# Graph attention over a sparse matrix: two units of a layer interleaved, and edges coded by run and distance in the scan

### What is the reference?

```python
h = jnp.maximum(_layernorm(x, axis=-1), 0.0)
x = x + _L0_gnn_ref(h, adj, W0, a0)      # and three more layers of this form

def _L0_gnn_ref(x, adj, W, a):
    h = x @ W
    s_src, s_dst = h @ a[:F_out, 0], h @ a[F_out:, 0]
    e = leaky_relu(s_src[:, None] + s_dst[None, :])
    e = jnp.where(adj > 0, e, NEG_INF)
    return softmax(e, axis=1) @ h
# Layer 1: the same with another slope. Layer 3: four heads of 32 features, then elu.
# Layer 2: weights of att below 1e-4 become zero, the rest are multiplied by the
# number of valid edges, and elu(h + h_prime) is returned.
```

### Which lines change?

In the layers the rounds of the loops run to NU + 2 instead of NU + 1. In round u TensorE places and spreads unit u and sums the rows of unit u-1 in three parts between these steps; VectorE weighs unit u-1 in round u and combines unit u-2. In layer 2 the weight splitting, the least weight and the dropping of small weights are three functions that stand in two rounds. The last four tiles form three units of two, one and one tile instead of one unit of four. In the scan, for items from 2 on, a found edge is kept as the code 32 * (length of its run - distance) + run - 20, in one operation instead of three; a code of a position past the run's end is not positive and ScalarE turns it into zero. `decode_columns` turns the codes back into columns at the start of the layers, ahead of the gathers of unit 1.

```diff
-GROUPING = [[t] for t in range(8)] + [[t, t + 1] for t in range(8, 24, 2)] + [list(range(t, t + 4)) for t in range(24, 64, 4)]
+GROUPING = [[t] for t in range(8)] + [[t, t + 1] for t in range(8, 24, 2)] + [list(range(t, t + 4)) for t in range(24, 60, 4)] + [[60, 61], [62], [63]]
...
+SUM_PARTS = [TURN_PIECES[unit.u] if unit.hub else
+             [range(0, unit.chunks // 4), range(unit.chunks // 4, 3 * unit.chunks // 4), range(3 * unit.chunks // 4, unit.chunks)]
+             for unit in UNITS]
...
@@ the scan on GpSimd, ScalarE and VectorE @@
+            for runs, at in ((8, 0), (16, 8)):
+                for r in range(runs):
+                    pool.memset(run_codes[:, at + r:at + r + 1],
+                                float(32 * (run_bounds(runs)[r + 1] - run_bounds(runs)[r]) + r - OFFSET)).then_inc(s_base_fill, 1)
...
+                if i >= 2:
+                    nc.scalar.activation(picked[:, i % 2, 0:n], picked[:, i % 2, 0:n], ACT.Relu).then_inc(s_picks_clean, 1)
+                    act.wait_ge(s_picks_clean, i - 1)
                 nc.scalar.activation(is_key[:, i % 2, 0:n], picked[:, i % 2, 0:n], ACT.Sign,
...
+                elif i >= 2:
+                    runs = item_runs(i)
+                    at = {8: 0, 16: 8}[runs]
+                    flat = keys[:, 0:8 * runs]
+                    k = flat.rearrange("p (r e) -> p r e", e=8)
+                    done = i + 2
+                    dve.wait_ge(s_searched, i + 1)
+                    nc.vector.scalar_tensor_tensor(k, where[:, par, 0:runs, :], -32.0,
+                                                   run_codes[:, at:at + runs].unsqueeze(2).broadcast_to([P, runs, 8]),
+                                                   ALU.mult, ALU.add).then_inc(s_keys, 1)
+                    yield
+                    dve.wait_ge(s_keys, done)
+                    nc.vector.tensor_reduce(over[:, i:i + 1], k[:, :, 7], AX, ALU.max)
...
-                    nc.vector.scalar_tensor_tensor(top, top, 0.0, top, ALU.is_equal, ALU.max).then_inc(s_picked, 1)
+                    nc.vector.scalar_tensor_tensor(top, top, 0.0, top, ALU.is_le, ALU.max).then_inc(s_picked, 1)
...
@@ the layers on VectorE @@
+            def decode_columns():
+                step = 0
+                for lo, hi, far in ((CHUNK0[1], CHUNK0[4], run_step(2)), (CHUNK0[4], CHUNKS_ALL, run_step(5))):
+                    n = hi - lo
+                    code = columns[:, lo:hi]
+                    r, b, c = y_sp.bitcast(U32)[:, lo:hi], exp_y[:, lo:hi], relu_y[:, lo:hi]
...
+                    nc.vector.scalar_tensor_tensor(code, c, -float(OFFSET), code, ALU.add, ALU.add).then_inc(s_decoded, 1)
+                    step += 6
...
-                    for u in range(NU + 1):
-                        quad = QUAD_DONE.get(u - 1) if l < 3 else None
-                        late = QUAD_DONE.get(u - 2) if l < 3 else None
-                        if late is not None:
-                            node_add(dve, l + 1, late)
-                            node_split(dve, l + 1, late)
+                    for u in range(NU + 2):
+                        quad = QUAD_DONE.get(u - 2) if l < 3 else None
+                        late = QUAD_DONE.get(u - 3) if l < 3 else None
                         if u == 0:
                             hub_biggest(l)
                         elif u < NU:
                             by_place(l, UNITS[u])
-                        if u:
-                            combine_rows(l, UNITS[u - 1])
+                        if u >= 2:
+                            combine_rows(l, UNITS[u - 2])
+                        if 0 < u <= NU:
+                            if l == 2:
+                                drop_small(l, UNITS[u - 1])
+                            weigh(l, UNITS[u - 1])
                         if u < NU:
                             row_shift(l, UNITS[u])
-                        if u and l >= 2:
-                            elu_rows(l, UNITS[u - 1])
+                        if u >= 2 and l >= 2:
+                            elu_rows(l, UNITS[u - 2])
                         if quad is not None:
-                            node_stats(dve, l + 1, quad, x_ready(l, u - 1))
+                            node_stats(dve, l + 1, quad, x_ready(l, u - 2))
                         if u < NU:
                             edge_scores(l, UNITS[u])
+                            if l == 2:
+                                split_weights(l, UNITS[u])
                         if quad is not None:
                             node_normal(nc.vector, l + 1, quad)
-                        if u < NU:
-                            if l == 2:
-                                drop_small(l, UNITS[u])
-                            weigh(l, UNITS[u])
+                        if late is not None:
+                            node_add(dve, l + 1, late)
+                            node_split(dve, l + 1, late)
+                        if u < NU and l == 2:
+                            least_weights(l, UNITS[u])
...
@@ the layers on TensorE @@
-                    for u in range(NU + 1):
-                        quad = QUAD_DONE.get(u - 1) if l < 3 else None
+                    for u in range(NU + 2):
+                        quad = QUAD_DONE.get(u - 2) if l < 3 else None
+                        summed = UNITS[u - 1] if 0 < u <= NU else None
                         if u < NU:
                             place(l, UNITS[u])
+                        if summed:
+                            sum_rows(l, summed, 0)
+                        if u < NU:
                             spread(l, UNITS[u])
+                        if summed:
+                            sum_rows(l, summed, 1)
+                        if u < NU and l == 2:
+                            sum_weights(l, UNITS[u])
                         if quad is not None:
                             node_transpose(pe, l + 1, quad)
-                        if u < NU:
-                            if l == 2:
-                                sum_weights(l, UNITS[u])
-                                spread_least(l, UNITS[u])
-                            sum_rows(l, UNITS[u])
+                        if summed:
+                            sum_rows(l, summed, 2)
+                        if u < NU and l == 2:
+                            spread_least(l, UNITS[u])
                         if quad is not None:
                             node_product(pe, l + 1, quad)
```

More of the change, by code:

```diff
@@ L103, in item_keys, with run_step @@
     return HUB_KEYS[i] if i < 2 else 8 * tile_rounds(i - 1)
+OFFSET = 20
+def run_step(i):
+    return N // item_runs(i) ** 2
 def halves_before(i):
@@ L321, in gat_kernel @@
         inside = carve(64 * 8).rearrange("p (a b) -> p a b", b=8)
+        run_codes = carve(24)
         where = carve(2 * 64 * 8).bitcast(U32).rearrange("p (c a b) -> p c a b", c=2, b=8)
@@ L356, in gat_kernel @@
         least_parts = carve(6).bitcast(BF16).rearrange("p (t j) -> p t j", j=3)
-        recip, keep, scale = carve(16), carve(4), carve(4)
+        recip, keep, scale = carve(16), carve(4), carve(12)
         kept = carve(UNITS[0].chunks)
@@ L399, in gat_kernel @@
         s_picked = sem("s_picked")
+        s_picks_clean = sem("s_picks_clean")
+        s_decode_step = sem("s_decode_step")
+        s_decoded = sem("s_decoded")
         s_deg = sem("s_deg")
@@ L831, in _ @@
                         if l == 3:
[L832 to L835, removed]
+                            if unit.u >= 3:
+                                save_x(UNITS[unit.u - 3])
+                        elif unit.u - 3 in QUAD_DONE:
+                            save_table(l + 1, QUAD_DONE[unit.u - 3])
                     if l < 3:
-                        save_table(l + 1, QUADS - 1)
+                        for u in range(NU - 3, NU):
+                            if u in QUAD_DONE:
+                                save_table(l + 1, QUAD_DONE[u])
                         save_mean(l + 1)
@@ L840, in _ @@
                     else:
-                        save_x(UNITS[-1])
+                        for unit in UNITS[-3:]:
+                            save_x(unit)
                 sp.wait_ge(s_out, 16 * NU)
@@ L965, in _ @@
                         rows = rows_of(l, unit)
+                        if l == 0 and unit.u == 1:
+                            pool.wait_ge(s_decoded, 2)
                         for c in range(unit.chunks):
@@ L1134, in spread_least, with sum_rows @@
                 op.then_inc(s_least_spread, 1)
-            def sum_rows(l, unit):
+            def sum_rows(l, unit, part):
                 g, wide = l * NU + unit.u, F if l == 2 else F + HEADS[l]
[L1138 to L1143, removed]
-                    pe.wait_ge(s_turned32, n + 1)
[L1145 to L1151, removed]
+                rows, cs = rows_of(l, unit), SUM_PARTS[unit.u][part]
+                n = turn_piece(l, unit.u, part if unit.hub else 0)
+                first = cs[0] if unit.hub else 0
```

(66 more changed lines are left out.)

### What did one profiled run look like?

One profiled execution on the slowest core, in us unless ns is written; L12 is line 12 of the kernel. 1 busy time (PEld: TensorE's weight loads), 2 busy tenths in 40 slices (PEclk: granted clock), 3 DMA queues, 4 the chain that ended last, 5 costly groups with the idle time before them and its releaser, 6 DMA issues.

```text
span 2807.5 us, 59587 instructions
## 1 busy us (share of the span) xinstructions
PE 1412.9 (50%) x23450; PEld 1305.7 (47%) x23450; DVE 1724.0 (61%) x5414; ACT 967.0 (34%) x2028; POOL 1698.4 (60%) x2121
## 2 busy tenths in 40 slices
PE   0266454544442655554455555255555544666554
PEld 0266444444431545454355554254455544555554
DVE  6979999999992454453244545235545453576555
ACT  6467778888871112121011122011111221012121
POOL 1276555555546777773777775477747502777774
PEclk9999999999999866665666567566656665677766
DMA  8679999999983444442434443243433312444442
GB/s 295 234 307 376 363 377 406 397 383 399 407 330 91 107 122 129 113 113 80 103 98 104 133 101 88 81 108 94 105 87 96 92 37 72 101 119 123 142 115 72
DMA packets 166509, 498.34 MB, mean 178 GB/s; under 512 B 32424, under 2 KB 100256, under 8 KB 148816
## 3 DMA queue, kind: packets, MB, share of 16 engines
q1 hardware_dynamic: 119024, 404.83, 39.3%
q0 software_dynamic: 47200, 89.64, 14.6%
HBM read 450.01 MB, written 44.34 MB: 176 GB/s over the span
## 4 chain that ended last, share of the span: by engine, by line
DVE 28%; PE 28%; POOL 18%; issue 15%; ACT 5%; DMA 5%; SPq 1%; DVEq 0%; ACTq 0%; POOLq 0%
POOL arena L969 15%; PE AG L1149 14%; DVE arena L1553 9%; DVE arena L1757 5%; ACT arena L1269 3%; DMA owner_dram<-arena 3%; PE AG L1014 3%; PE D L1098 2%; DVE z L598 2%; PE D L1110 2%; DMA arena<-in_adj 1%; DVE stats L575 1%; PE PT L1014 1%; POOL arena L917 1%; POOL arena L937 1%
## 5 line engine op out<-in xcount | busy, mean ns | idle before, releaser
L969 POOL DMA_INDIRECT arena<-table,columns x1332 | 1259.3, 945 | 662.8 <-issue 411.0
L1149 PE MATMUL AG<-arena 128*128 128x129 f32 (+2 forms) x2664 | 535.5, 388 | 238.3 <-DVE arena L1757 238.0
L1553 DVE FIND_INDEX8 arena<-ones,arena 128x8 uint32<-128x136 bf16 (+15 forms) x592 | 637.6, 1080 | 0.0
L1149 PEld LDWEIGHTS AG<-arena 128*128 128x128 f32 x2664 | 512.3, 297 | 256.8 <-DVE arena L1757 256.8
L1269 ACT ACTIVATE arena<-arena 128x896 bf16<-128x896 int32 (+17 forms) x656 | 511.8, 863 | 60.2 <-DMA arena<-in_adj 42.8
L937 POOL TENSOR_SCALAR arena<-iota_row,arena 128x128 bf16<-128x128 f32 x333 | 196.1, 607 | 160.9 <-DMA owner_dram<-arena 158.7
L1014 PE MATMUL AG<-arena 128*128 128x3 bf16 x5960 | 172.1, 167 | 80.6 <-issue 46.7
L1014 PEld LDWEIGHTS AG<-arena 128*128 128x128 bf16 x5960 | 167.2, 105 | 92.5 <-issue 48.3
L1757 DVE TENSOR_TENSOR arena<-arena,PT 128x1536 f32<-128x1536 f32 (+6 forms) x104 | 193.5, 1861 | 21.2 <-ACT arena L1370 20.3
L917 POOL TENSOR_SCALAR arena<-arena,first 128x544 bf16<-128x544 f32 (+9 forms) x63 | 119.9, 1903 | 131.9 <-ACT first L1282 131.4
L1110 PE MATMUL D<-hs,arena 128*128 128x2 bf16 (+1 forms) x3996 | 121.2, 166 | 152.7 <-DVE hs L1690 152.7
(11 more groups left out here) (165 smaller groups left out, 2387.2 us busy)
## 6 DMA issues: line engine op xcount, KB each, us to landing
arena<-in_adj SPq DMA_DIRECT2D x128, 2048.0 KB, 11.1
arena<-table,columns POOLq DMA_INDIRECT x1332, 2.6
table<-hs SPq DMA_DIRECT2D x48, 270.0 KB
arena<-turned_dram SPq DMA_DIRECT2D x28, 384.0 KB
arena<-owner_dram SPq DMA_DIRECT2D x28, 384.0 KB
arena<-turned_dram SPq DMA_DIRECT2D x20, 512.0 KB
arena<-owner_dram SPq DMA_DIRECT2D x20, 512.0 KB
arena<-turned_dram SPq DMA_DIRECT2D x24, 320.0 KB
```

The source lines that it names most:

```text
L969: pool.indirect_dma_start(out=rows[0:n, c, :], out_offset=None, in_=tables[l], in_offset=bass.IndirectOffsetOnAxis(ap=columns[0:n, unit.ch ...
L1149: op = nc.tensor.matmul(AG[:, 256 * (t % 4):256 * (t % 4) + wide], turned32[n % 2][:, (c - cs[0]) * P:(c - cs[0] + 1) * P], rows[:, c, 0:w ...
L1553: op = nc.vector.max_index(where[:, i % 2, r, :], ones[:, 0:8], flags[i % 2][:, places[r]:places[r] + bounds[r + 1] - bounds[r] + 8])
```

### How long did it take before?

| What | Value |
|---|---|
| time, median of 3 runs | 2804.38 us |
| the profiled execution: its own time, and its span | 2809.29 us, 2807.5 us |
| mean granted TensorE clock | 0.763 |
| first gather starts, last gather starts | 866.7 us, 2780.5 us |
| busy share of PE, DVE, ACT, POOL | 50%, 61%, 34%, 60% |
| busy in 866 to 1340 us (474 us): PE, DVE, POOL | 238.29, 197.93, 329.93 us |
| busy in 1840 to 2350 us (510 us): PE, DVE, POOL | 275.25, 254.11, 273.66 us |

### What happened to the run time?

New time over old: 0.9656, so faster.

With the change the kernel took 2707.74 us (median of four runs, 2706.67 to 2713.55) against 2806.22 us before (2799.55 to 2808.15): a ratio of 0.9656, with a 95% interval from 0.9642 to 0.967. That is 98 us, or 3.4%, faster. The forecast was 2640 us with a range from 2600 to 2695; the measured time lies above it.

What follows compares the result with a forecast made beforehand. Behind the scan, the kernel was taken as a race between GpSimd's gathers and each unit's work. From 2804 us, 132 (layer ends), 25 (ring), 3 (last drain) and 5 (scan) came off: 2639, say 2640 us, range 2600 to 2695.

Steps and rivals of the forecast that it cites:

- A layer's gathers cost 416 us and set the floor: In each layer, 333 gather chunks on GpSimd at 1.25 us each cost 416 us; four layers cost 1,665 us.
- The decoding of the columns under the gathers of unit 0: At the start of the layers, decoding the scan's codes runs under unit 0's gathers and costs nothing.
- Every unit will fit under its gathers: In the layers, each unit's work takes no longer than its gathers; before, a layer 2 unit took 24.4 against 20 us.
- Each layer end shrinks to a drain of 28 us, since the last units are smaller: At the first three layer ends, GpSimd's waits for the next table shrink to 28 us each, removing 9 + 23 + 100 us.
- About 10 us of ring waits: GpSimd's 35.5 us of waits for ring space go, less about 10 us as units hold space longer: 25 us gained.
- The last layer's drain gives 3 us: After the last layer's final gather, the remaining work shortens by perhaps 3 us.
- The scan gives 5 us, since the transfers are at their limit too: In the scan, removing two VectorE operations per item saves 30 us of VectorE, but only 5 us counted, as DMA is full.

### Why the prediction missed: layer 2 as forecast, the layer ends and the ring not

**The cause of the measured gain.** Of the 101.9 us between the two profiled spans, 102.6 us come from layer 2 (its gathers took 450.5 us and take 419.5; the wait behind them was 127.7 us and is 56.1 us), and the rest nearly cancels. With the interleaved order taken out of layer 2 alone the kernel took 2820.56 us, 0.5% more than before the change; with it in layer 2 alone, 2722.56 us. Layer 2 has the longest chain inside a unit: weights split, summed, a least weight spread back, and only then the weighing and the row sums. In the order of before, a unit of 12 chunks was weighed 22 to 23 us after the one ahead of it, although its gathers took 15 us, so the weighing fell behind: it began 18.5 us after the last gather of unit 0 and 100.9 us after that of the last unit. With a unit's sums between the next unit's steps it stays 16 to 24 us behind for most of the layer.

**"A layer's gathers cost 416 us and set the floor": right.** Layers 0 and 1 take 414.4 and 414.0 us. The decoding of the columns under the gathers of unit 0 cost nothing, as forecast: in layer 0 no gather waited for it.

**"Every unit will fit under its gathers": right in steady state.** In layer 2 VectorE now waits 4.94 and 2.68 us for gathered rows at the start of a unit. It is wrong for the three small last units of a layer, as told below.

**"Each layer end shrinks to a drain of 28 us, since the last units are smaller": this is the step that failed.** The ends are 36.6, 42.5 and 56.1 us, together 51 us more than the 84 forecast, and that is three quarters of the 68 us by which the forecast was short. The 28 us rested on no row, only on the 37.2 us of layer 0 less something for smaller last units. Each end has two parts: from the end of the last gather to the start of the last weighing, and from there to the next layer's first gather. In us, from the timelines:

| kernel | layer 0 | layer 1 | layer 2 |
|---|---|---|---|
| before: old order, one last unit of four tiles | 14.0 + 23.2 | 25.2 + 26.2 | 100.9 + 26.8 |
| old order in layers 0 and 1, three small last units | 31.7 + 16.0 | 41.8 + 17.1 | (interleaved) |
| interleaved, one last unit of four tiles | 14.2 + 21.2 | 14.3 + 22.0 | 18.4 + 30.1 |
| full change: interleaved, three small last units | 21.1 + 15.5 | 25.2 + 17.3 | 38.3 + 17.8 |

Two things were wrong in the step.

First, smaller last units make an end longer, not shorter. They do shorten the second part, as forecast (from 21.2 to 15.5 us in layer 0), but a small unit saves gathers and not its round, so the first part grows by more (from 14.2 to 21.1 us). Units of 3 chunks need 3.75 us of gathers, and their weighings in layer 0 followed 7.9 and 5.5 us after the ones ahead of them, in layer 2 12.3 and 8.7 us. With the last four tiles as one unit again the kernel took 2692.87 us, 14.9 us less than the full change; its ends are 35.4, 36.3, 48.4 and 28.2 us. I had expected the opposite.

Second, 28 us was too short for the chain behind the last gather in any case. With one last unit of four tiles the first three ends are still 36 us above the 84 forecast; the three small units add the other 15 us.

The interleaved order is not what makes the ends long. It does make a unit later inside a layer: unit u-1 is weighed in round u, behind `by_place` of unit u, which waits for unit u's gathers, so in layer 0 the weighing began 8 to 14 us after a unit's last gather before the change and begins 13 to 24 us after it now. But at the end of a layer no further gathers hold the round up. With one last unit of four tiles the last weighing of layer 0 starts 14.2 us after the last gather in the interleaved order and 14.0 us in the old one, and in layer 1, where the old order had fallen behind, 14.3 against 25.2 us. With the three small units the ends of layers 0 and 1 are 11.1 and 16.4 us shorter interleaved than in the old order (36.6 and 42.5 against 47.7 and 58.9 us).

Nothing overlaps the tail behind the last weighing in this kernel. In layer 0 of the full change the last gather ends at 1277.0 us and the last weighing starts 21.1 us later. The timeline of all engines from there, cut to the chain:

```profile
1298.12 0.55 DVE L1836 TENSOR_TENSOR arena<-arena,PT 128x384 f32<-128x384 f32 x1
...
1302.96 1.11 DVE L615 TENSOR_SCALAR z<-xs,mv,rstd 128x128 f32<-128x128 f32 x4 [0.60 <-ACT rstd L607]
1304.13 1.11 PE L625 MATMUL ZT<-ident,z 128*128 128x128 f32 x4 [3.75 <-DVE z L615]
...
1307.05 1.07 PE L644 MATMUL ZT<-wext,z_t 128*128 128x130 f32 x4
...
1310.42 0.40 SPq L792 DMA_DIRECT2D table<-hbar_row  x1
...
1313.64 0.95 POOL L995 DMA_INDIRECT arena<-table,columns  x1 [36.62 <-DMA table<-hbar_row]
```

From 1298.12 to 1313.64 us the quad's norm, transpose, product, copy and splitting follow one another, then the last row's store takes 3.2 us until GpSimd may go on: 15.5 us.

**"About 10 us of ring waits": 21.0 us were measured.** In layer 3 a single wait of 17.4 us is new. Layer 3's start in the timeline, cut to unit 0 and unit 1:

```profile
2309.41 6.29 DVE L1707 TENSOR_TENSOR arena<-PT,arena 128x1920 bf16<-128x1920 f32 x3 [9.54 <-DMA arena<-table,columns]
2315.62 4.67 DVE L1836 TENSOR_TENSOR arena<-arena,PT 128x4352 f32<-128x4352 f32 x1
...
2320.32 0.33 SPq L829 DMA_DIRECT2D arena<-owner_dram  x1
...
2325.98 3.93 PE L1124 MATMUL D<-arena 128*128 128x128 bf16 x45
2329.74 2.92 PE L1177 MATMUL AG<-arena 128*128 128x132 f32 x24
...
2333.63 5.20 PE L1177 MATMUL AG<-arena 128*128 128x132 f32 x44
...
2339.11 0.94 POOL L995 DMA_INDIRECT arena<-table,columns  x1 [17.38 <-PE AG L1177]
```

Unit 0 (34 chunks) is weighed only at 2315.62 us, behind unit 1's `by_place`, which had waited 9.54 us for unit 1's gathers. Units 0 and 1 need 49 places of the owner buffer, and it has 48, so unit 1's owner matrices are fetched only when unit 0 is weighed (2320.32 us). Unit 1's placing waits for them, and unit 0's row sums stand behind that placing in TensorE's queue. TensorE stood idle for 27.3 us before that placing. Unit 0 gives its ring space back at the end of the sums, and GpSimd has waited for it. The Trainium skill says on the page "PSUM — Partial Sum Buffer", section "Engine vs sequencer instructions", that matmuls start and complete in program order. The trace agrees: the sums began at 2329.74 us, 3.8 us after the start of the placing and when it was done, although the weighing was over by 2320.3 us. With unit 0 weighed and summed in its own round and nothing else changed, the kernel took 2686.01 us, 21.7 us less than the full change, and all ring waits together were 1.2 us. That run takes away both delays at once, the late weighing and the placing ahead of the sums, so the share of each is not shown.

**"The last layer's drain gives 3 us": it gave nothing** (26.0 us before and 26.1 us after).

**"The scan gives 5 us, since the transfers are at their limit too": right in size.** The first gather started 4.1 us earlier. In five executions of this scan it started at 860.5 to 865.0 us, against 866.7 and 866.6 us in two of the scan with columns, so the 4.1 us is no larger than that spread; by the timed runs with and without the coding it is about 5 us, not clear of noise. The forecast put the removed work at 30 us of VectorE. The durations of the two operations add up to 28 us, but VectorE's busy time from 0 to 860 us fell by 16 us only (787.36 to 771.32 us), and its waits for ScalarE's flags in the whole scan grew by 15 us (26.1 to 40.9 us). From 500 to 780 us of the full change:

```profile
500.00:780.00 280.00, 135.32 (x3350) 121.44 (x3351) 268.83 (x669) 230.81 (x437) 141.36 (x232) 1.00 1.00 398
```

VectorE was busy for 274.49 us of this stretch before and is for 268.83 us, and the DMA engines moved 397 GB/s before and move 398. Leaving the overflow search out of the coded scan as well, another 5 us of VectorE's busy time, gave nothing clear of noise (2707.82 us). Most of what VectorE gave up turned into waiting for flags, so VectorE alone does not set the scan's pace. That the transfers do is the likeliest reading, not shown by itself: no run made the transfers lighter, and ScalarE, whose busy time from 0 to 860 us rose from 625.94 to 639.78 us with its extra operation, stays a rival. The page "DMA: Bandwidth & Descriptors" of the Trainium skill, section "Bandwidth", gives 425 GB/s for one core alone with 16 MB transfers issued from GpSimd. The 398 GB/s here, mostly 2 MB transfers issued from SyncE, are 94% of that.

**The sum of the misses**: 51 us at the layer ends, 11 us of ring waits, 3 us of the last drain and 1 us of the scan make 66 of the 68 us. The last 2 us are the kernel before, which the forecast took at 2804 us and which measured 2806 us beside the change.

### What carries over to other kernels?

Interleaving two units pays where the unit's chain of small steps is slower than the stream that feeds it. Find such a stage by the distance between a unit's last gather and its first use: it grew from 18.5 to 100.9 us in layer 2, which gave nearly all of the gain, and from 10.0 to 25.2 us in layer 1, whose end gained 9 us; in layer 0 it stayed within 8 to 14 us, and there the change gave 1.5 us. Where a stage ends in a barrier, follow the chain from the last gather to the first one of the next stage instead of scaling an old number, and count a small last unit with its whole round and not with its share of the data. The first unit of a stage often holds the most buffer space: look at what its release now stands behind, and let it go through alone if the next unit cannot start without it.

### What did the runs show of the hardware?

The granted TensorE clock of the scan differed between executions while its work took the same time. From 0 to 860 us it was 1.00 in the profile of the full change:

```profile
0.00:860.00 860.00, 400.77 (x10130) 365.07 (x10130) 771.32 (x2096) 639.78 (x1352) 437.00 (x813) 1.00 0.90 350
```

and 0.60 in the profile of the kernel with one last unit of four tiles, whose scan is the same:

```profile
0.00:860.00 860.00, 397.59 (x10130) 362.58 (x10130) 770.13 (x2064) 640.00 (x1352) 436.94 (x813) 0.60 0.90 350
```

TensorE was busy 400.77 and 397.59 us. Most of these matmuls have 3 columns (5960 of them on one line took 167 ns each at 1.00 and 166 ns at 0.60), but it is not a matter of size: 64 products of 128x130 in f32 took 457 ns each at 1.00 and 458 ns at 0.60. The layers show what the two levels of the clock cost such a product. Here are three groups of four of them in the profile of the full change, the first in the scan and the others in layer 0:

```profile
509.17 1.22 PE L644 MATMUL HN<-wext,z_t 128*128 128x130 f32 x4
...
1283.60 0.71 PE L644 MATMUL HN<-wext,z_t 128*128 128x130 f32 x4
...
1306.02 1.24 PE L644 MATMUL HN<-wext,z_t 128*128 128x130 f32 x4 [0.78 <-ACT z_t L634]
```

The granted clock was 1.00 (2.4 GHz) from 1282 to 1286 us and 0.50 (1.2 GHz) from 1298 to 1309 us. The group in the scan took as long as the one at 0.50, although the clock on record there is 1.00. So the granted clock on record does not tell how fast the scan's matmuls ran; why it differs between executions no run shows.

In layer 2 the clock fell from 0.62 to 0.55 as TensorE's busy time rose from 292 of 579 us to 313 of 476 us. While the gathers set the pace, no cost of this shows. In the drain of layer 0 the lower level does cost something: the last quad's transpose and its two products took 1.11, 1.24 and 1.07 us there, against 0.66, 0.71 and 0.61 us at 1282 to 1285 us, which is 1.4 us in all. The drain before the change had the same (1.12, 1.24 and 1.07 us).
